# Eight-head layers of a four-layer graph network: eight places for x, moves counted per head, the first queries issued by ScalarE, the mask made by GpSimd alone

**Profile.** One profiled execution on the slowest core, in us unless ns is written; L12 is line 12 of the kernel. 1 busy time (PEld: TensorE's weight loads), 2 busy tenths in 40 slices (PEclk: granted clock), 3 DMA queues, 4 the chain that ended last, 5 costly groups with the idle time before them and its releaser, 6 DMA issues. The chain is left out here.

```text
span 4159.9 us, 100826 instructions
## 1 busy us (share of the span) xinstructions
PE 3869.6 (93%) x39024; PEld 3363.6 (81%) x39024; DVE 3103.1 (75%) x6318; ACT 2741.0 (66%) x5174; POOL 1528.9 (37%) x1251
## 2 busy tenths in 40 slices
PE   4999999999996798969999999997799999999997
PEld 3788888888885687859899898986688888888886
DVE  3887888888885676636666666665588888888887
ACT  3999999999995222223333333332689989998997
POOL 3334234234320211136666666663232132133121
PEclk9999999999998899989999999998899999999998
DMA  4323323423321111133333333332433233333330
GB/s 116 86 70 100 98 70 100 103 70 96 94 57 45 46 41 42 42 101 98 92 103 97 93 97 93 98 92 71 118 96 99 77 102 102 81 101 94 85 81 27
DMA packets 193548, 351.18 MB, mean 84 GB/s; under 512 B 29872, under 2 KB 135088, under 8 KB 193072
## 3 DMA queue, kind: packets, MB, share of 16 engines
q1 hardware_dynamic: 193072, 344.71, 30.2%
HBM read 202.00 MB, written 41.94 MB: 59 GB/s over the span
## 5 line engine op out<-in xcount | busy, mean ns | idle before, releaser
L782 DVE CUSTOM_DVE_ANT_0 l_probs<-l_scores,l_penalty 128x1024 f32<-128x1024 f32 x1024 | 1238.6, 1218 | 73.6 <-PE l_turned L637 39.3
L928 ACT ACTIVATE l_probs<-l_probs,l_row_min 128x1024 f32<-128x1024 f32 x1024 | 1189.1, 1161 | 72.4 <-DVE l_row_min L782 68.0
L637 PE MATMUL l_turned<-l_ident,l_probs 128*128 128x128 f32 x8192 | 1085.8, 275 | 23.0 <-ACT l_probs_t L753 19.5
L637 PEld LDWEIGHTS l_turned<-l_ident,l_probs 128*128 128x128 f32 x8192 | 919.4, 141 | 195.7 <-issue 122.5
L753 ACT COPY l_probs_t<-l_turned 128x512 f32<-128x512 f32 x1536 | 850.2, 591 | 53.7 <-PE l_turned L637 53.0
L616 PE MATMUL l_scores<-l_k_stack,l_q_stack 96*128 96x512 f32 x2048 | 700.3, 429 | 50.0 <-DVE l_row_min L782 28.1
L1415 POOL TENSOR_SCALAR l_penalty<-l_adj 128x1024 f32<-128x1024 int32 x128 | 467.4, 3651 | 291.1 <-DVE l_row_min L1584 283.1
L656 PE MATMUL l_summed<-l_probs_t,l_values 128*32 128x128 f32 x16384 | 500.3, 274 | 1.5 <-ACT l_probs_t L753 1.5
L753 DVE COPY l_probs_t<-l_turned 128x512 f32<-128x512 f32 x512 | 352.2, 688 | 186.9 <-PE l_turned L637 183.4
L1545 ACT ACTIVATE l_probs<-l_probs,l_row_min 128x1024 f32<-128x1024 f32 x128 | 147.4, 1152 | 495.6 <-DVE l_row_min L1584 495.6
L656 PEld LDWEIGHTS l_summed<-l_probs_t,l_values 128*32 128x32 f32 x16384 | 431.6, 110 | 44.4 <-issue 42.4
(11 more groups left out here) (207 smaller groups left out, 7828.2 us busy)
## 6 DMA issues: line engine op xcount, KB each, us to landing
l_penalty<-adj SPq DMA_DIRECT2D x128, 512.0 KB, 3.6
l_adj<-adj SPq DMA_DIRECT2D x128, 512.0 KB, 3.8
l_k_stack<-l_part_high SPq DMA_DIRECT2D x256, 128.0 KB, 2.4
l_q_stack<-l_part_high SPq DMA_DIRECT2D x256, 128.0 KB, 2.4
l_k_stack<-l_part_low SPq DMA_DIRECT2D x128, 128.0 KB, 2.4
l_q_stack<-l_part_low SPq DMA_DIRECT2D x128, 128.0 KB, 2.4
l_x_in<-after SPq DMA_DIRECT2D x16, 1024.0 KB, 7.1
after<-l_result SPq DMA_DIRECT2D x128, 128.0 KB, 3.7
```

What stands on the lines that cost most here:

```text
L637: op = nc.tensor.transpose(turned[half % 2][:, j * P:(j + 1) * P], probs[:, item % RING, k * P:(k + 1) * P], ident[:])
L782: nc.vector.tensor_tensor_reduce(out=probs[:, item % RING, :], in0=scores[item % 2][:], in1=penalty[:, tile, :], scale=1.0, scalar=3.0e38, ...
L928: nc.scalar.activation(probs[:, item % RING, :], probs[:, item % RING, :], ACT.Exp, bias=row_min[:, head:head + 1], scale=-1.0, accum_out= ...
```

**Starting point.**

| what | before |
|---|---|
| time, median of 3 runs (range) | 4161.85 us (4157.12 to 4164.53) |
| the profiled execution's own time; its span | 4161.74 us; 4159.9 us |
| mean granted clock of TensorE, as a share of full | 0.975 |
| busy over the span: TensorE, VectorE, ScalarE, GpSimd | 93%, 75%, 66%, 37% |
| layer 0 with its start; layers between; layer 3 | 0 to about 1300 us; to about 2890; to the end |
| SyncE issues the first 24 moves of layer 0 | from 58.05 to 74.15 us, 0.6 us each |
| the median time from a move's issue to its landing | 2.4 us |
| GpSimd's compare-and-multiply of layer 3's penalty (L578), 128x1024 | 3701 ns each, 64 of them |

**Reference program.**

```python
def layer_0(x, adj, edge, ...):          # edge is adj itself here; B=8, H=8, HD=32
    nx = ln(x, ln1_g, ln1_b)
    q, k, v = (heads(nx @ w + b) for w, b in ((wq, bq), (wk, bk), (wv, bv)))
    bias = where(adj > 0, 0.1 * edge * adj, -inf)[:, None]
    attn = softmax(einsum("bhqd,bhkd->bhqk", q, k) / sqrt(HD) + bias)
    x1 = x + (merge(einsum("bhqk,bhkd->bhqd", attn, v)) @ wo + bo)
    return x1 + (gelu(ln(x1, ln2_g, ln2_b) @ w1 + b1) @ w2 + b2)

def layer_3(x, adj, ...):                # no layer norm ahead, one behind
    scores = where(adj == 0, -inf, einsum("bnhd,bmhd->bhnm", q, k) / sqrt(HD))
    h = merge(einsum("bhnm,bmhd->bnhd", softmax(scores), v)) @ Wo + bo
    return ln(h + x, gamma, beta)
```

**Patch.** In both eight-head layers x has eight places instead of six. The semaphore that counted all moves to the stacks becomes eight, one for keys and one for queries of each of the four heads of a group; TensorE waits for those of a head before that head's first item of a group, and only ScalarE waits for the slots of the parts. The 12 moves of the very first pair of query blocks are issued by ScalarE; all others stay with SyncE. In layer 0 GpSimd makes the mask in two passes, min(adj, 1) - 1 and then times -MASK, and ScalarE's mask is gone.

```diff
--- before.py
+++ after.py
@@ -280,9 +280,9 @@
 P_SLOTS = 5
 VALUE_TILES = BANK // DIM
 VALUE_UNITS = TILES // VALUE_TILES
-MOVES = 3 * GROUP
+MOVES = 3
 PART_SLOTS = 2 * HALVES
-INPUT_RING = 6
+INPUT_RING = TILES
 HEADS_RING = TILES + 1
 
 
@@ -416,8 +416,7 @@
         stats = m.sb("stats", [P, TILES, STATS])
         moments = m.sb("moments", [P, TILES, 2])
         if pre_norm:
-            edge, mask = m.sb("edge", [P, SEQ]), m.sb("mask", [P, 1])
-            fill(nc, mask[:], MASK, tag + "_mask")
+            edge = m.sb("edge", [P, SEQ])
         scores = [m.ps(f"scores{i}", [P, SEQ]) for i in range(2)]
         turned = [m.ps(f"turned{i}", [P, BANK]) for i in range(2)]
         summed = m.ps("summed", [P, P])
@@ -428,13 +427,13 @@
         s_summed, s_heads, s_inverse = m.sem("summed"), m.sem("heads"), m.sem("inverse")
         s_reciprocal = m.sem("reciprocal")
         s_side, s_rounded, s_side_free = m.sem("side"), m.sem("rounded"), m.sem("side_free")
-        s_moved = m.sem("moved")
+        s_moved = {which: [m.sem(f"moved_{which}{j}") for j in range(GROUP)] for which in ("k", "q")}
         s_x = [m.sem(f"x{i}") for i in range(INPUT_RING)]
         s_adj = [m.sem(f"adj{t}") for t in range(TILES)]
         s_penalty, s_value, s_squared, s_mask = m.sem("penalty"), m.sem("value"), m.sem("squared"), m.sem("mask")
         s_stats, s_moments, s_shifted, s_deviation = (m.sem("stats"), m.sem("moments"), m.sem("shifted"),
                                                       m.sem("deviation"))
-        s_normed = m.sem("normed")
+        s_normed, s_absent = m.sem("normed"), m.sem("absent")
         s_heads_high, s_heads_low = m.sem("heads_high"), m.sem("heads_low")
         s_rows = [m.sem(f"rows{i}") for i in range(OUT_RING)]
         s_residual, s_gained, s_result = m.sem("residual"), m.sem("gained"), m.sem("result")
@@ -476,6 +475,31 @@
         def tiled(dram, b):
             return dram[b].rearrange("(t p) d -> p t d", p=P)
 
+        def move(eng, work):
+
+            n = work[1]
+            which, _, group = of_block(n)
+            stack, parts = ((k_stack, (part_high, part_low, part_high)) if which == "k" else
+                            (q_stack, (part_high, part_high, part_low)))
+            first = (n - 1) % PART_SLOTS
+            eng.wait_ge(s_side_free, index[work] + 1)
+            g = n // TILES
+            if g:
+
+                eng.wait_ge(s_scores, ITEMS * (g - 1) + GROUP_ITEMS * (group + 1))
+            for j in range(GROUP):
+                head = GROUP * group + j
+                for s, part in enumerate(parts):
+                    eng.dma_start(stack[s * HEAD_DIM:(s + 1) * HEAD_DIM, head, :].bitcast(F32),
+                                  part[j * HEAD_DIM:(j + 1) * HEAD_DIM, first:first + HALVES].rearrange(
+                                      "p n c -> p (n c)").bitcast(F32)).then_inc(s_moved[which][j], 16)
+
+        def ends_pair(work):
+            return work is not None and work[0] == "block" and work[1] % HALVES == HALVES - 1
+
+
+        first_queries = ("block", HALF - 1)
+
         with nc.Block() as block:
 
             @block.sync
@@ -517,27 +541,6 @@
                         sp.wait_ge(s_result, n + 1)
                     sp.dma_start(tiled(out_dram, g)[:, t, :], rows[:, n % OUT_RING, :]
                                  ).then_inc(s_out[n % OUT_RING], 16)
-
-                def move(work):
-
-                    if work is None or work[0] != "block" or work[1] % HALVES != HALVES - 1:
-                        return
-                    n = work[1]
-                    which, _, group = of_block(n)
-                    stack, parts = ((k_stack, (part_high, part_low, part_high)) if which == "k" else
-                                    (q_stack, (part_high, part_high, part_low)))
-                    first = (n - 1) % PART_SLOTS
-                    sp.wait_ge(s_side_free, index[work] + 1)
-                    g = n // TILES
-                    if g:
-
-                        sp.wait_ge(s_scores, ITEMS * (g - 1) + GROUP_ITEMS * (group + 1))
-                    for j in range(GROUP):
-                        head = GROUP * group + j
-                        for s, part in enumerate(parts):
-                            sp.dma_start(stack[s * HEAD_DIM:(s + 1) * HEAD_DIM, head, :].bitcast(F32),
-                                         part[j * HEAD_DIM:(j + 1) * HEAD_DIM, first:first + HALVES].rearrange(
-                                             "p n c -> p (n c)").bitcast(F32)).then_inc(s_moved, 16)
 
                 for n in range(INPUT_RING):
                     load_x(n)
@@ -547,14 +550,17 @@
                     store_row(output_tile(p - 1 if pre_norm else p - 2))
                     load_row(output_tile(p + 1))
                     load_next_x(first_work(p))
-                    move(first_work(p))
+                    if ends_pair(first_work(p)) and first_work(p) != first_queries:
+                        move(sp, first_work(p))
                     load_next_x(second_work(p))
                     g, u = divmod(p, UNITS)
                     if 0 <= g < BATCH - 1 and u >= TILES:
                         load_adj(g + 1, u - TILES)
                 for i in range(OUT_RING):
                     sp.wait_ge(s_out[i], 16 * (tiles // OUT_RING))
-                sp.wait_ge(s_moved, 16 * MOVES * BATCH * TILES // HALVES)
+                for j in range(GROUP):
+                    for which in ("k", "q"):
+                        sp.wait_ge(s_moved[which][j], 16 * MOVES * BATCH * GROUPS)
 
             @block.gpsimd
             def _(pool):
@@ -571,6 +577,12 @@
                         pool.wait_ge(s_value, n + 1)
                         nc.gpsimd.tensor_tensor(edge[:], edge[:], edge[:], ALU.mult).then_inc(s_squared, 1)
                         pool.wait_ge(s_squared, n + 1)
+
+                        nc.gpsimd.tensor_scalar(penalty[:, t, :], adj, 1.0, 1.0, ALU.min,
+                                                ALU.subtract).then_inc(s_absent, 1)
+                        pool.wait_ge(s_absent, n + 1)
+                        nc.gpsimd.tensor_scalar(penalty[:, t, :], penalty[:, t, :], -MASK, 0.0, ALU.mult,
+                                                ALU.add).then_inc(s_mask, 1)
                         pool.wait_ge(s_mask, n + 1)
                         nc.gpsimd.tensor_tensor(penalty[:, t, :], penalty[:, t, :], edge[:],
                                                 ALU.subtract).then_inc(s_penalty, 1)
@@ -609,9 +621,10 @@
                     if item >= 2:
 
                         pe.wait_ge(s_min, item - 1)
-                    if item % GROUP_ITEMS == 0:
-
-                        pe.wait_ge(s_moved, 16 * MOVES * HALVES * (item // GROUP_ITEMS + 1))
+                    if item % GROUP_ITEMS < GROUP:
+
+                        for which in ("k", "q"):
+                            pe.wait_ge(s_moved[which][head % GROUP], 16 * MOVES * (item // GROUP_ITEMS + 1))
                     for n in range(HALVES):
                         op = nc.tensor.matmul(scores[item % 2][:, n * BANK:(n + 1) * BANK],
                                               q_stack[0:STACK, head, tile * P:(tile + 1) * P],
@@ -762,11 +775,6 @@
                 xt, tile = xt_high if highs else xt_low, n % TILES
                 return xt[:, :, tile * P:(tile + 1) * P], bank[:, 0:DIM].rearrange("p (k q) -> p k q", q=P)
 
-            def block_slots_free(eng, n):
-                if n >= PART_SLOTS:
-
-                    eng.wait_ge(s_moved, 16 * MOVES * ((n - PART_SLOTS) // HALVES + 1))
-
             @block.vector
             def _(dve):
                 def least(item):
@@ -806,7 +814,6 @@
                     to, source = side_views(work, False)
                     of, _ = side_views(work, True)
                     if what == "block":
-                        block_slots_free(dve, n)
                         which, _, group = of_block(n)
                         bias = bias_k if which == "k" else bias_q
                         nc.vector.scalar_tensor_tensor(to, source, bias[:, group:group + 1], of.bitcast(F32),
@@ -955,21 +962,16 @@
                     act.wait_ge(s_side, index[work] + 1)
                     to, source = side_views(work, True)
                     if what == "block":
-                        block_slots_free(act, n)
                         which, _, group = of_block(n)
+                        if n >= PART_SLOTS:
+
+                            for j in range(GROUP):
+                                act.wait_ge(s_moved[which][j], 16 * MOVES * (n // PART_SLOTS))
                         bias = bias_k if which == "k" else bias_q
                         nc.scalar.activation(to, source, ACT.Identity,
                                              bias=bias[:, group:group + 1]).then_inc(s_rounded, 1)
                     else:
                         nc.scalar.copy(to, source).then_inc(s_rounded, 1)
-
-                def make_mask(n):
```

(9 more changed lines are left out.)

**Effect.** Run time went down by 0.98%.

The changed kernel took 4119.85 us (median of 4, 4116.9 to 4125.87) against 4161.61 us before on the same chip: a ratio of 0.9902, 95% interval 0.9885 to 0.992, so 41.8 us or 1% faster. The prediction was 4096 us, 66 us faster. The profiled execution after had a span of 4117.2 us, 42.7 us shorter than the one before.

What follows compares the result with a forecast made beforehand. The prediction took TensorE to set the pace in steady batches, held back in layer 0 by ScalarE's masks. Masks 30, places 18 and moves 18 sum to 66 us, so 4162 - 66 = 4096 us, range 4076 to 4124.

Steps and rivals of the forecast that it cites:

- taking the masks from ScalarE gives back 3.3 to 5 us in each of 7.5 stretches, 30 us: Layer 0's mask half batches: without 1.15 us masks between ScalarE's exponentials and copies, TensorE regains 25 to 37 us, taken as 30.
- GpSimd's new passes are free: Layer 0 penalties: two passes of about 1.05 us each make 7.4 us, near 8 with gaps, under a unit's 9.7 us.
- that case, 10.6 us: Layer 0 penalties on GpSimd: with one slow pass alone, 10.6 us, the slack of several units would absorb it mostly.
- eight places give 8 + 10 us: Starts of layers 0 and 3: x tiles 6 and 7 load before the adjacency, ending VectorE's waits; 18 us in both.
- the moves, counted per head and issued by two engines, give 9 us in each layer: Starts of both layers: first score no longer waits for all 24 moves, 0.6 us each on one queue; 18 us in both.
- The rival of 4200 us: Layer 0: both GpSimd passes cost 3.7 us, a penalty 13 us against 9.7, residual rows late; about 4200 us; slower 0.05.

**Why the prediction was right in its direction and range, and too high by 24 us.**

**The main cause of the measured outcome.** The changed kernel is 41.8 us faster: 27 us come from the steady batches of layer 0, 21 from the starts of the two layers up to the first move, by the eight places of x, 6 from the moves, less 11 us by which GpSimd delays the first batch and 2 us on the way to the end. The largest part, 27 us, comes mainly from a copy on VectorE that GpSimd holds up less. Layer 0 has seven stretches (half batches of 75 to 82 us) in which GpSimd makes penalties. In the kernel before, the four copies of 128x256 in each of them took 6.8 us instead of 1.2, because they were issued while GpSimd ran its subtraction; all 28 ended 0.15 us behind it. GpSimd waited each time for ScalarE's mask, and by the timeline that put the subtraction where the copies were. With the mask on GpSimd the two meet otherwise, and the four copies take 2.1 to 5.0 us, 24.5 us in all seven stretches against 47.6 before: 23 us less. The test: with the copy replaced by a reduction that always takes 0.42 us, the kernel before fell from 4161 to 4139.1 us with all masks left on ScalarE, and the changed kernel took 4118.2 us, hardly less than its 4119.9. The two then differ by 21 us, not 42, and by 0.8 us in a steady batch, not by 3.8 to 4.6 (the first of these batches, 1.1, aside).

The Trainium skill, "SBUF — State Buffer", section "Who interferes with whom", says that a VectorE copy that uses both port pairs and a GpSimd instruction exclude each other for a whole instruction, and that tensor_reduce never contends. The trace agrees for GpSimd's instructions of 1.05 to 2.4 us: the copy ends 0.15 us after them, and the reduction has one duration everywhere. It differs for GpSimd's slow passes of 3.65 us: there a copy went through 1.2 us after their start at the latest, and one issued 1.9 us into such a pass took its usual 0.29 us.

**Step: taking the masks from ScalarE gives back 3.3 to 5 us in each of 7.5 stretches, 30 us.** The size was about right, 27 us for layer 0 behind its first batch, of which the seven stretches gave 24.6 (0.7 to 5.2 us each). But the mechanism was wrong. The size had been read from TensorE's missing time, which is the same whatever holds TensorE up; that moving the mask would win it back was luck, since GpSimd's subtraction moved away from the copies with it. TensorE was busy 71.11 of 75 us in the half in which ScalarE makes masks, and the prediction read that as the cost of the 1.15 us masks in ScalarE's fixed order. But GpSimd is busy in the same half, and VectorE's copies were slow there and in no other part of layer 0. With the copy's duration made equal in both kernels, the difference was 0.8 us in a batch, so about 6 us in layer 0 are the masks' own; the other 21 us are the copy's, close to the 23 us by which the copies became shorter. The means of VectorE's instructions by form, half against half, would have shown it: the copy took 1703 ns in one and 294 in the other.

**Step: GpSimd's new passes are free.** This failed. The multiply took 1.07 us as estimated; the minimum-subtract took 3.66 us, like the compare-and-multiply of layer 3. A penalty takes 10.5 us instead of the 8 of the sum. The prediction had named that case, 10.6 us, and said that the slack of several units absorbs most of it. In the steady batches it does. In the first batch it does not: there the change moves the first scores from 76 to 56 us, while GpSimd starts its eight penalties only 10 us earlier, and the deviations for the next batch stand behind the sixth. VectorE waited 5.63, 2.97 and 2.25 us for them, 10.9 us in all. With the mask in one multiply-and-add of 1.05 us these waits were gone and the kernel took 4110.4 us (4103.6 to 4116.8).

**Step: eight places give 8 + 10 us.** Right: 10.7 and 10.4 us in the traces, of which some 1.3 us in layer 0 are not the places'. With six places the changed kernel took 4136.9 us, 17 us more. That is less than 20 because in layer 3 the moves then no longer meet the adjacency: the fourth item came 20.2 us after the first move instead of 24.5.

**Step: the moves, counted per head and issued by two engines, give 9 us in each layer.** This was mis-sized: 4.2 and 2.0 us. The first item did come early, by 10.0 us beyond the x places in layer 0, but the pipeline needs all four heads, and the fourth came only 4.2 us early. The prediction took the 0.6 us between two moves for SyncE's issue time. It was also the time of the transfer, 128 KB at 208 GB/s: with two issuers the landing time doubled from 2.4 to 4.8 us. With SyncE alone the kernel took 4122.3 us, within the noise of 4119.9, so what the moves gave is not owed to the second issuer. That leaves the counts per head; no run took these alone away. In layer 3 the adjacency, now loaded behind all eight tiles of x, lay on the same transfers: the first scores came 14.75 us after the first move, and 9.8 us with six places.

**The sum.** 66 us predicted: 30 + 18 + 18. Measured: 27 + 21 + 6 - 11 - 2 = 41, within 2 us of the spans' difference of 42.7. The missed 25 us are the moves (12) and GpSimd in the first batch (11); the smaller misses, 3 us too little for the starts, 3 too much for the steady batches and the 2 at the end, make the rest. The rival of 4200 us did not come about, since only one of the two passes was slow. What remains open is the 1.9 us that layer 3 loses (about 1 us of it goes with its own copies, which took 13.8 us in seven half batches instead of 12.7), and why the four copies' sum varies from batch to batch in the changed kernel (2.1 to 5.0 us); that it depends on the phase between the two engines was only read from the timeline.

**What to carry to other kernels.**

Before a slow half of a loop is put down to the engine whose extra work is in it, compare the mean duration of every form of instruction in the two halves: an instruction of 0.29 us that takes 2 us beside another engine's is a cause, and can be exchanged for a form that does not meet it. Before moves are spread over two issuers, divide their bytes by their spacing; if that is the rate of the transfers, only the order of arrival is left to gain. A change that makes the start earlier shortens the slack of the engine that did not start earlier, so that engine's backlog is to be summed from its own new start.

**What the runs showed of the hardware.**

- GpSimd's two-operation instruction on 128x1024 from int32 took 1.05 us with multiply and add, 3.66 us with minimum and subtract, and 3.70 us with compare and multiply.
- VectorE's copy of 128x256 within SBUF took 0.29 us alone and up to 2.06 us beside GpSimd (2.3 us in the kernel with one fast mask pass); it ended 0.15 us after GpSimd's instruction of 1.05 to 2.4 us. The same values by a reduction over one element took 0.42 us, alone or beside it.
- Beside GpSimd's passes of 3.65 us (minimum and subtract, or compare and multiply) the copy ended at the latest 1.2 us after the pass began if it started in its first 0.9 us, and took 0.29 us if it started later, while GpSimd's pass around it took 3.85 us.
- VectorE's reciprocal of 128x256 took 1.74 us, four times the 0.42 us of the reduction of the same shape.
- Twenty-four moves of 128 KB between 32 partitions took 18 us from the first issue to the last landing, from one queue or two, and the landing time of each went from 2.4 to 4.8 us.
